# Gate division in log space in an attention, scan and expert kernel: a reciprocal and two multiplies replaced by logarithms, and a reordered drain

## The edit

The division moves into the exponent. VectorE keeps the sum in gate_total and adds EPS times the sum to the forget gate, instead of two reciprocals. ScalarE takes two logarithms, of the raised forget gate and of the sum, instead of one. The scan runs over their difference. GpSimd drops its two multiplies; it now adds the scanned logarithm and the logarithm of the sum, as the first operation of the next step, and the exponentials of ScalarE wait for that. New info uses the undivided input gate. In the drain, the order on each engine changes, the rotation of the last outputs and the last total move from GpSimd to VectorE, four of the weight subtractions come later, and the last quarter of the down weights is loaded earlier.

```diff
@@ POOL
-            def normal_gates(d):
+            def with_total(d):
                 if d.there:
-                    pool.wait_ge(v_rc.sem, v_rc.of(d))
-                    pool.tensor_tensor(fg[:], fg[:], rc[:], ALU.mult)
-                    pool.tensor_tensor(ig[:], ig[:], rc[:], ALU.mult).then_inc(g_gate.sem, 1)
+                    pool.wait_ge(v_cum.sem, v_cum.of(d))
+                    pool.tensor_tensor(gate_total[:], lc[:, :, 0:NT], gate_total[:], ALU.add).then_inc(g_gate.sem, 1)
...
             def step(s):
                 n = s.batch
+                with_total(n("dec"))
                 rope_k(n("g_k"))
-                normal_gates(n("gates"))
                 rope_q(n("g_q"))
                 rope_outputs(n("g_o"))
                 scatter(n("scat"))
...
@@ POOL drain
-                normal_gates(last(1))
-                rope_outputs(last(0))
+                with_total(last(2))
                 scatter(last(3))
+                with_total(last(1))
                 scatter(last(2))
-                normal_gates(last(0))
@@ ACT
-                    act.wait_ge(g_gate.sem, g_gate.of(d))
+                    act.wait_ge(v_raised.sem, v_raised.of(d))
...
-                    act.activation(lr[:], fg[:], ACT.Ln, bias=eps_sb[:, 0:1]).then_inc(a_ln.sem, 1)
+                    act.activation(lr[:], fg[:], ACT.Ln)
+                    act.activation(gate_total[:], gate_total[:], ACT.Ln).then_inc(a_ln.sem, 1)
...
             def decays(d):
-                    act.wait_ge(v_cum.sem, v_cum.of(d))
+                    act.wait_ge(g_gate.sem, g_gate.of(d))
...
-                        act.activation(scaling[:, k], lc[:, k, 0:NT], ACT.Exp, scale=-1.0, bias=lc[:, k, NT:NT + 1])
+                        act.activation(scaling[:, k], gate_total[:, k], ACT.Exp, scale=-1.0, bias=lc[:, k, NT:NT + 1])
@@ DVE
-            def reciprocal(d, k):
+            def raised_forget(d):
                 if d.there:
                     v.wait_ge(v_sum.sem, v_sum.of(d))
-                    v.reciprocal(rc[:, k], rc[:, k]).then_inc(v_rc.sem, 1)
+                    v.scalar_tensor_tensor(out=fg[:], in0=gate_total[:], scalar=EPS, in1=fg[:],
+                                           op0=ALU.mult, op1=ALU.add).then_inc(v_raised.sem, 1)
...
-                        last = v.tensor_tensor_scan(lc[:, k, 1:NT + 1], ones_row[:], lr[:, k], 0.0, ALU.mult, ALU.add)
+                        last = v.tensor_tensor_scan(lc[:, k, 1:NT + 1], lr[:, k], gate_total[:, k], 0.0, ALU.add, ALU.subtract)
...
-                reciprocal(n("gsum1"), 0)
-                reciprocal(n("gsum2"), 1)
+                raised_forget(n("gsum1"))
@@ DVE after the drain
-            up_low(1)
-            up_low(2)
+            gate_low(2)
+            gate_low(3)
+            up_low(0)
...
                     if n_x.i is None and n_x.offset == 0:
+                        up_low(1)
+                        up_low(2)
                         up_low(3)
```

More of the change, by code:

```diff
@@ L281, in build @@
         fg, ig = middle([2, NT]), middle([2, NT])
-        rc = middle([2, NT])
+        gate_total = middle([2, NT])
         lr = middle([2, NT])
@@ L328, in build @@
             ("y", "cum", "new", "v", "q", "k", "mx", "mt", "x1", "hid", "lg", "dm", "oh", "slot"))
-        v_rc = event("v_rc", 2)
+        v_raised = event("v_raised")
         v_max, v_tr = event("v_max", NH), event("v_tr", 2)
@@ L590, in _ @@
             all_steps(sp, step_and_weights)
+            sp.wait_ge(v_new.sem, v_new.of(last(0)))
+            sp.wait_ge(a_dec.sem, a_dec.of(last(0)))
+            sp.wait_ge(x1_stored.sems[last(0).par], x1_stored.of(last(0)))
+            load_experts(wd_all, w_down, PARTS - 1, down_w_in)
             sp.wait_ge(ends_ready, 1)
@@ L596, in _ @@
                 sp.dma_start(sorted_rows[bass.ds(row, P), :], pad_rows[:]).then_inc(pads_in, 16)
[L597 to L600, removed]
             sp.wait_ge(pads_in, 16 * NE)
@@ L958, in drain @@
                 exp(last(0), 7)
+                outputs(last(0), 3)
                 gate_high(0)
-                outputs(last(0), 3)
                 gate_high(1)
-                gate_high(2)
                 residual_rows(last(1))
@@ L965, in drain @@
                 hidden_rows(last(2))
-                gate_high(3)
                 turned_outputs(last(0))
+                gate_high(2)
                 decays(last(1))
                 shares(last(2))
+                gate_high(3)
                 up_high(0)
@@ L975, in drain @@
                 up_high(1)
+                retention(last(0))
+                decays(last(0))
                 shares(last(1))
-                retention(last(0))
                 up_high(2)
-                decays(last(0))
                 up_high(3)
@@ L1093, in gate_sum @@
                     if d.has(1):
-                        v.wait_ge(g_gate.sem, g_gate.of(d.back(1)))
-                    v.scalar_tensor_tensor(out=rc[:], in0=fg[:], scalar=EPS, in1=ig[:],
-                                                           op0=ALU.add, op1=ALU.add).then_inc(v_sum.sem, 1)
-            def reciprocal(d, k):
+                        v.wait_ge(a_dec.sem, a_dec.of(d.back(1)))
+                    v.scalar_tensor_tensor(out=gate_total[:], in0=fg[:], scalar=EPS, in1=ig[:],
+                                           op0=ALU.add, op1=ALU.add).then_inc(v_sum.sem, 1)
+            def raised_forget(d):
                 if d.there:
                     v.wait_ge(v_sum.sem, v_sum.of(d))
-                    v.reciprocal(rc[:, k], rc[:, k]).then_inc(v_rc.sem, 1)
+                    v.scalar_tensor_tensor(out=fg[:], in0=gate_total[:], scalar=EPS, in1=fg[:],
+                                           op0=ALU.mult, op1=ALU.add).then_inc(v_raised.sem, 1)
             def normalise(c, n):
@@ L1152, in new_info @@
                     v.wait_ge(pe["h"].sem, pe["h"].of(d))
-                    v.wait_ge(g_gate.sem, g_gate.of(d))
+                    v.wait_ge(a_i.sem, a_i.of(d))
                     if d.has(1):
@@ L1293, in _, with last_rope_outputs, last_with_total @@
             all_steps(v, step, [(steps, V_STEPS * UNROLL)], DRAIN)
+            def last_rope_outputs():
+                c = last(0)
+                v.wait_ge(v_tr.sem, v_tr.of(c))
+                v.wait_ge(g_v.sem, g_v.of(c))
+                v.wait_ge(g_o.sem, g_o.of(c.back(1)))
+                flat = o_norm[:].rearrange("p c f -> p (c f)")
+                tt(t1[:], flat, ro[:, 0], ALU.mult).then_inc(v_steps, 1)
+                tt(t2[:], flat, ro[:, 1], ALU.mult).then_inc(v_steps, 1)
+                v.wait_ge(v_steps, steps.up(2))
+                v.wait_ge(pe["aro"].sem, pe["aro"].of(c.back(1)))
+                to = o_rope[:].rearrange("p c (h a i) -> p (c h) a i", h=NH, a=2)
+                t1v, t2v = (t[:].rearrange("p (g i a) -> p g i a", i=HALF, a=2) for t in (t1, t2))
+                tt(to[:, :, 0], t1v[:, :, :, 0], t1v[:, :, :, 1], ALU.add).then_inc(v_steps, 1)
+                v.wait_ge(v_steps, steps.up(1))
+                tt(to[:, :, 1], t2v[:, :, :, 0], t2v[:, :, :, 1], ALU.add).then_inc(g_o.sem, 1)
+            def last_with_total():
+                v.wait_ge(v_cum.sem, v_cum.of(last(0)))
+                tt(gate_total[:], lc[:, :, 0:NT], gate_total[:], ALU.add).then_inc(g_gate.sem, 1)
             def drain():
@@ L1299, in drain @@
                 gate_sum(last(1))
-                reciprocal(last(1), 0)
-                reciprocal(last(1), 1)
+                raised_forget(last(1))
                 take_ranks(last(3))
-                gate_low(0)
+                places(last(3))
                 normalise(last(0), 0)
                 normalise(last(0), 1)
-                gate_low(1)
+                last_rope_outputs()
+                take_logits(last(2))
                 new_info(last(1))
-                places(last(3))
-                take_logits(last(2))
+                top_two(last(2))
                 cumulate(last(1))
-                gate_low(2)
-                top_two(last(2))
-                gate_low(3)
+                gate_low(0)
                 residual(last(0))
@@ L1319, in drain @@
                 places(last(2))
+                gate_low(1)
                 gate_sum(last(0))
-                reciprocal(last(0), 0)
-                reciprocal(last(0), 1)
+                raised_forget(last(0))
+                new_info(last(0))
+                cumulate(last(0))
+                last_with_total()
                 take_logits(last(1))
                 top_two(last(1))
[L1325 to L1328, removed]
                 scaled_info(last(0))
@@ L1331, in drain @@
                 add_decayed(last(0))
-                up_low(0)
+                take_ranks(last(1))
+                places(last(1))
                 take_logits(last(0))
```

## The program it belongs to

```
forget_gate = sigmoid(x @ W_f.T + b_f)
input_gate  = sigmoid(x @ W_i.T + b_i)
gate_sum    = forget_gate + input_gate + EPS          # EPS = 1e-8
forget_norm = forget_gate / gate_sum
input_norm  = input_gate / gate_sum
new_info    = input_norm * (x @ W_h.T + b_h)
log_cumprod = cumsum(log(forget_norm + EPS))          # along the tokens
scaling     = exp(log_cumprod[last] - padded(log_cumprod)[:-1])
hidden      = cumsum(scaling * new_info) + exp(log_cumprod) * initial_hidden
```

## The kernel as it stood

| | before |
|---|---|
| median of 3 runs | 1752.5 us (1746.14 to 1755.05) |
| profiled execution, its span | 1752.91 us, 1751.0 us |
| busy share PE / DVE / ACT / POOL | 91% / 81% / 66% / 55% |
| stretch 400 to 900 us (steps): busy PE / DVE / ACT / POOL | 465.06 / 482.47 / 401.94 / 390.29 us of 500 |
| DVE reciprocal, 128x256, one (two to a step) | 1706 ns |
| DVE sum of the gates, 128x512, one | 683 ns |
| ACT logarithm, 128x512, one | 722 ns |
| DVE subtraction of a quarter of the expert weights in the drain, in the chain | 2.18 to 2.20 us |
| last scatter's transfer in the chain, from 1061.70 us | 7.45 us |
| first expert block's transpose in the chain | 1072.77 us |

### One profiled run, no edit

How to read it: one execution, slowest core, us unless ns; L and a number is a source line. 1 busy time by engine, 2 the same in 40 slices (tenths; PEclk the granted TensorE clock), 3 DMA queues, 4 the chain that set the end, 5 groups by cost and what they waited for, 6 DMA issues and landing times.

```text
span 1751.0 us, 38901 instructions
## 1 busy us (share of the span) xinstructions
PE 1585.5 (91%) x10530; PEld 1249.5 (71%) x10531; DVE 1426.1 (81%) x2915; ACT 1157.7 (66%) x1947; POOL 964.4 (55%) x844
## 2 busy tenths in 40 slices
PE   3889999999999999999998845999999999999997
PEld 3467776767676777677676634888888888888886
DVE  3678999999999999999999686777777777777775
ACT  2467787878787878888887772555555555555554
POOL 3475887777777878787876451333333333333333
PEclk8799999999999999999999876999999999999998
DMA  5455444444434353535354233333333333333332
GB/s 166 118 145 140 132 142 116 132 124 120 127 114 135 108 141 106 149 106 148 107 146 147 98 116 99 57 58 54 58 53 55 56 56 56 56 56 56 56 56 34
DMA packets 144485, 174.83 MB, mean 100 GB/s; under 512 B 18096, under 2 KB 128944, under 8 KB 139440
## 3 DMA queue, kind: packets, MB, share of 16 engines
q1 hardware_dynamic: 118128, 137.94, 28.3%
q0 software_dynamic: 25728, 35.67, 11.7%
q10 hardware_dynamic: 576, 0.56, 0.1%
HBM read 102.98 MB, written 70.59 MB: 99 GB/s over the span
## 4 chain that ended last, share of the span: by engine, by line
PE 55%; DVE 21%; issue 8%; ACT 3%; DMA 1%; DVEq 1%; POOL 0%; POOLq 0%; ACTq 0%; SPq 0%
PE ps_st L1690 11%; PE ps_st L1715 11%; PE ps_job L1727 7%; DVE mx L1060 6%; PE ps_job L1452 5%; PE ps_job L1731 4%; PE ps_sm L1706 3%; PE ps_job L1480 3%; PE ps_job L1539 3%; DVE mid_mem L1030 3%; DVE mid_mem L1185 2%; PE ps_sm L1517 2%; PE ps_st L1498 2%; PE ps_sm L1699 2%; DVE stage_mem L1030 2%
## 5 line engine op out<-in xcount | busy, mean ns | idle before, releaser
L747 POOL DMA_INDIRECT out_rows<-ysb,xb x136 | 212.0, 1559 | 472.4 <-DVE ysb L1397 412.9
L1060 DVE TENSOR_REDUCE mx<-ps_sm 128x2 f32<-128x512 f32 x512 | 335.7, 683 | 31.8 <-PE ps_sm L1517 31.3
L999 ACT CAST wd_parts<-wd_all 128x1024 fp32r x136 | 142.6, 1048 | 289.6 <-PE ps_job L1731 289.4
L1030 DVE TENSOR_TENSOR wd_parts<-wd_all,wd_parts 128x1024 fp32r<-128x1024 f32 x136 | 166.7, 1226 | 183.8 <-ACT wd_parts L999 183.4
L787 ACT ACTIVATE att_mem<-ps_st 128x1024 f32<-128x1024 f32 x256 | 264.3, 1034 | 3.1 <-PE ps_st L1498 2.1
L1715 PE MATMUL ps_st<-wu_high,xb_T 128*128 x544 | 203.8, 415 | 0.0
L1690 PE MATMUL ps_st<-wg_high,xb_T 128*128 x544 | 194.0, 397 | 6.2 <-issue 4.9
L1517 PE MATMUL ps_sm<-scores_mem 96*128 96x256 bf16 x1024 | 187.5, 280 | 11.9 <-DVE mx L1060 6.9
L630 POOL TENSOR_TENSOR mid_mem<-stage_mem 128x512 f32<-128x512 f32 x64 | 86.1, 1345 | 166.8 <-ACT stage_mem L774 166.5
L1452 PE MATMUL ps_job<-mid_mem 128*128 128x256 f32 x736 | 177.1, 383 | 0.0
L706 POOL DMA_INDIRECT sorted_rows<-hrow,slots x128 | 128.9, 1007 | 82.0 <-DVE slots L1250 42.8
(11 more groups left out here) (206 smaller groups left out, 3840.6 us busy)
## 6 DMA issues: line engine op xcount, KB each, us to landing
scores_mem<-k_parts SPq DMA_DIRECT2D x384, 64.0 KB, 2.4
xb<-sorted_rows SPq DMA_DIRECT2D x136, 136.0 KB, 2.1
k_parts<-stage_mem SPq DMA_DIRECT2D x32, 384.0 KB
q_parts<-stage_mem SPq DMA_DIRECT2D x32, 384.0 KB
scores_mem<-q_parts SPq DMA_DIRECT2D x32, 384.0 KB, 5.0
stage_mem<-in_xT SPq DMA_DIRECT2D x32, 256.0 KB, 2.8
scores_mem<-q_parts SPq DMA_DIRECT2D x32, 256.0 KB, 5.4
mid_mem<-in_xT SPq DMA_DIRECT2D x32, 256.0 KB, 2.7
```

The costliest lines, as they stand in the source:

```text
L747: pool.indirect_dma_start(out=out, out_offset=bass.IndirectOffsetOnAxis(ap=xb[:, n.par, ROW_ID:ROW_ID + 1].bitcast(U32), axis=0), in_=ysb[ ...
L999: act.copy(wd_parts[:, :, 0], wd_all[:, bass.ds(column, 2 * FF)].rearrange("p (k d) -> p k d", k=4)).then_inc(f_wh.sem, 1)
L1030: return v.tensor_tensor(o, a, b, op)
L1060: v.tensor_reduce(mx[:, :, h], ps_sm[h % 2][:], AX.X, ALU.max).then_inc(v_max.sem, 1)
```

## Expected

The prediction took VectorE to pace the steps, TensorE close behind, and GpSimd's queued addition to decide the change. Its terms summed 1752.5 + 167 + 5 - 7 = 1918 us; it stated 1915 us, range 1850 to 1965 us.

## Measured

Slower: a run takes 8.8% more time than it did.

The changed kernel takes 1904.4 us (median of 4 runs, 1902.58 to 1906.49) against 1750.2 us for the kernel before (4 runs): a ratio of 1.088, 95% interval 1.0846 to 1.0914. It is slower by about 154 us.

The account below looks back on a forecast made before the run.

Parts of the forecast that it names:

- The reciprocals are worth almost nothing: VectorE in the steps: 3.34 us of reciprocals leave, 0.68 us replace them; almost no gain, as they lie while TensorE works.
- The prediction's opening: In the steps VectorE paces the kernel, busy for 482 of 500 us, with TensorE close behind.
- The addition starts after the value rotation, 7 us after its scan: GpSimd's step head: the addition queues behind the previous step's scatter and value rotation, which ends 7 us after the needed scan.
- VectorE scales 6.2 us later: In each step VectorE scales the new information at about 653.2 us, where it did so at 647.03.
- Nothing absorbs it; about 36 us a step in 27 steps: The delay passes through maxima 14 and 15, TensorE and the next scatter; the step grows from 30 to about 36 us.
- 167 + 5 forecast: Growth of the steps in us: 27 x 6.2 = 167 for the late scaling, 5 for the second logarithm.
- the first term: In each step, VectorE's scaling of the new information comes 6.2 us later.
- The 0.2 us a step for the second logarithm: ScalarE in the steps: the second logarithm adds 0.72 us of work, put at 0.2 us a step, 5 us in all.
- a lower granted clock and VectorE's shorter work: In the steps: TensorE's idle times could lower its clock and add more; VectorE's shorter work could return a microsecond a step.
- The drain gains 10 us and gives back 3: Drain: subtractions and reciprocals leaving its chain gain about 10 us; three subtractions behind the first expert block return about 3.
- The other side: If GpSimd's value rotation ends before the scan, the step stays at 30 us, total about 1743 us; no separate chance given.
- the net 7 us of the prediction's own drain terms: Drain and first expert block: about 10 us gained less about 3 us given back, entered as -7 in the sum.

## Review

### Why the prediction was right, and where it was off

The main cause of the measured outcome, 1904 us against 1750, is one position in GpSimd's order. The new addition stands at the head of the next step, so behind the scatter and the value rotation of the step before, and ScalarE's exponentials and VectorE's scaling wait for it. With the addition moved ahead of the value rotation and nothing else changed, the kernel took 1769.1 us. With an equal addition, for which the exponentials wait, put into that position in the kernel before, and the gates still divided by reciprocals, it took 1929.1 us.

- **The reciprocals are worth almost nothing.** Right. The prediction read this from the row maximum behind them, which waited for TensorE even so. With the addition on VectorE and GpSimd's rotation held until a comparison on VectorE was done, the change's other edits stayed and the addition no longer queued on GpSimd, and a step fell only from 29.58 to 29.47 us on average, the 0.69 us of VectorE's own addition included. With the queue in place the change's other edits were worth 0.5 us a step (961.3 us for 27 steps in the changed kernel, 974.4 in the kernel before with the queued addition), still far from the 2.7 us that left VectorE. The prediction's opening, that VectorE paces the steps, does not fit this: in the kernel with the addition on VectorE and the rotation held, VectorE was busy 439 of 500 us where it had been busy 482, TensorE 467 where it had been busy 465, and the step was the same.
- **The addition starts after the value rotation, 7 us after its scan.** Right in its order, 6.3 us in size. In the changed kernel the scan ends at 659.11 us, the rotation at 665.25, the addition starts at 665.39.
- **VectorE scales 6.2 us later.** The mechanism is right, the term too large: from the moment when VectorE writes the scatter slots to its scaling of the new information the time grew from 7.44 to 12.85 us, by 5.4. GpSimd's rotation ran faster than in the trace of before (its last two operations 0.72 us each, where they took 0.97 and 1.11) while VectorE stood waiting; with the addition ahead of the rotation, and VectorE at work beside it, they took 0.98 and 1.10 us.
- **Nothing absorbs it; about 36 us a step in 27 steps.** Right in number: 35.89 us, and 162.8 us over the 27 steps against 167 + 5 forecast. But the delay did not take the path that was forecast, and part of the agreement is chance. The prediction passed it on through VectorE's row maxima 14 and 15, for which TensorE would wait. In the trace TensorE stood idle 4.07 us for ScalarE's output copy, which is behind the late exponentials in ScalarE's order. After that the granted clock was 0.53 to 0.59, so most of the time at the lower of its two levels (1.2 and 2.4 GHz), and two projections took 6.7 us in place of 3.8. The transpose that reads the maxima 14 and 15 began 3.98 us after VectorE had them ready, where it had begun 0.08 us after (3.3 us on average over 14 steps). Against these 3.9 us, VectorE went from the scaling to the maxima in 3.62 us in place of 5.36, and the stretch from the transpose to row maximum 0 shrank from 5.73 us to 4.70. What was left, 1.1 us, made up for the 0.8 us that the first term had too much. The prediction named both, a lower granted clock and VectorE's shorter work, and gave neither a term; that they nearly cancelled was luck. The 0.2 us a step for the second logarithm can't be seen: from row maximum 0 to the next slots, where it runs, the time was 11.03 us against 11.16.
- **The drain gains 10 us and gives back 3.** Under-sized in both halves. From the slots of sequence 27, the last that are written in a step, to the first expert block the kernel gained 16.8 us, and the experts' stretch gave back 5.3. The forecast counted subtractions and reciprocals only. It left out that the last scatter's transfer would hold the chain for a shorter time, 4.30 us against 7.45; why it did is open. Five subtractions come later, not four: three leave the drain, and two join the one that already stood behind the first block. The three there take 6.6 us, TensorE waits 3.25 us for them, and the first up matmul starts 3.6 us later after the first transpose than before; the rest of the 5.3 was not traced.
- **Sum.** 1918 us by the terms, 1915 stated, 1904 measured. Of the 14 us between the terms and the result, 9 lie in the steps (162.8 against 172), 4.5 in the drain and its return (-11.5 net against -7) and 1 ahead of the first slots.
- **The other side, a step that stays at 30 us, did not come.** It needed GpSimd's value rotation to be over before the scan, and it is over 6.1 us after it. Its figure of 1743 us (1745.5 by the net 7 us of the prediction's own drain terms) can be set beside the change without the queue: with the addition on VectorE and GpSimd's rotation held clear of VectorE's comparison, the kernel took 1735.4 us.

The Trainium skill, page "TensorE: Matmul & The Clock Gate", section "What's actually happening", says that an idle TensorE falls to 1.2 GHz and gets 2.4 GHz back with activity. By that rule idle gaps in the steps would add time, and the trace agrees, with 0.57 granted from 668 to 676 us of the changed kernel and 1.00 in the same place of the kernel before.

### What to carry to other kernels

Fewer operations on an engine don't help if the one that is left sits in the wrong place: GpSimd's work fell by 1.3 us a step and the step grew by 6. For each operation that is put on another engine, read in the trace when its input is made and what that engine has queued before the operation's turn; here that difference was 6.3 us, and the step paid 6.1, as the consumers feed the next queue. Put such an addition directly behind the last thing that must precede it, and then look at what its new neighbour collides with.

### What the runs showed of the hardware

**A small VectorE operation can be held for the length of GpSimd's.** A comparison of 128 x 32 that takes 0.19 us took 3.24 us when it began just before GpSimd's two products of 128 x 512, and ended 0.06 us after the second one. Holding those products until VectorE was past the comparison brought it back to 0.19 us and the kernel from 1840.1 to 1735.4 us. Other operations with two inputs in SBUF show it on a smaller scale: the scaling of 128 x 512 took 1.53 us beside GpSimd's rotation and 0.69 us with GpSimd idle.

The Trainium skill, page "SBUF — State Buffer", section "SBUF: two separate sides", says that a VectorE operation with two inputs in SBUF and a GpSimd operation that reads SBUF contend for a pair of ports under an exclusive lock, which the first to start holds for its whole instruction. The comparison here, with both inputs in SBUF, agrees with being fully blocked rather than slowed. By the first-to-start rule it would have gone first, as its record begins 0.69 us before the first product, while a scatter descriptor ran; measured, it was held through two GpSimd instructions on end, 3.24 us for products of 1.28 us each.

**Where an idle gap of TensorE falls can change what it costs.** A gap of 4.1 us cost more one job later: before the forget projection the step took 35.89 us (35.60 on average over 27 steps), before the key and value projections, which row maximum 0 waits for, 37.03 us (36.27), with a granted clock of 0.50 through both. Between the two kernels only the place of the exponentials in ScalarE's order differs. A gap of 3.00 us in another kernel was followed by a granted 0.72 over 6 us.
